# Attention with a token softmax: first softmax spans of 2, 2 and 4 groups, and value products two groups ahead at the start

**Profiler page.** One profiled execution on the slowest core, in us unless ns is written; L12 is line 12 of the kernel. 1 busy time (PEld: TensorE's weight loads), 2 busy tenths in 40 slices (PEclk: granted clock), 3 DMA queues, 4 the chain that ended last, 5 costly groups with the idle time before them and its releaser, 6 DMA issues.

```text
span 452.4 us, 13507 instructions; the slowest of 8 cores (450.0 to 452.4 us)
## 1 busy us (share of the span) xinstructions
PE 422.2 (93%) x4800; PEld 358.7 (79%) x4800; DVE 365.5 (81%) x827; ACT 390.4 (86%) x1505; POOL 301.8 (67%) x574
## 2 busy tenths in 40 slices
PE   2588999999999999999999999999999999999974
PEld 2476788888888888888888888888888888767764
DVE  2798888988889888988888888988889888766652
ACT  2211999999999999999999999999999999899994
POOL 2722777677777777777777777777786777666641
PEclk9989999999999999999999999999999999999998
DMA  7132434434553454335653554345544433334331
GB/s 149 72 119 68 112 102 139 124 109 123 141 141 91 123 140 141 101 116 137 121 137 101 138 141 116 107 130 142 117 119 119 117 93 74 90 85 103 101 92 72
DMA packets 86659, 51.61 MB, mean 114 GB/s; under 512 B 69824, under 2 KB 70208, under 8 KB 86592
## 3 DMA queue, kind: packets, MB, share of 16 engines
q1 hardware_dynamic: 86592, 50.75, 42.7%
HBM read 17.17 MB, written 16.78 MB: 75 GB/s over the span
## 4 chain that ended last, share of the span: by engine, by line
PE 79%; ACT 12%; DVE 5%; DMA 2%; issue 1%; POOL 0%; SPq 0%; DVEq 0%
PE o_bank L491 13%; PE s_banks L466 13%; PE vru_banks L452 11%; PE t_bank L478 11%; ACT attn L265 6%; PE vru_banks L453 6%; PE qk_bank L441 6%; PE vru_banks L454 6%; PE qk_bank L442 6%; PE qk_bank L443 6%; ACT v L254 3%; ACT attn_t L259 2%; DMA x_in<-x 2%; DVE vr L337 2%; DVE xsum L329 1%
## 5 line engine op out<-in xcount | busy, mean ns | idle before, releaser
L228 POOL TENSOR_SCALAR attn<-attn,row_inv,unary 128x128 f32<-128x128 f32 x504 | 221.2, 456 | 116.9 <-DVE row_inv L356 115.6
L265 ACT ACTIVATE attn<-s_banks,neg_max 128x128 f32<-128x128 f32 x472 | 169.1, 384 | 8.5 <-DVE neg_max L350 6.9
L254 ACT COPY v<-vr 64x256 f32<-64x256 f32 x256 | 103.7, 405 | 2.3
L265 ACT ACTIVATION_READ_ACCUMULATOR attn<-s_banks,neg_max 128x1 f32 x472 | 104.5, 221 | 0.0
L217 POOL TENSOR_TENSOR x_lo<-x_in,x_hi 128x512 fp32r<-128x512 f32 x64 | 82.0, 1286 | 23.5 <-ACT x_hi L245 23.5
L452 PE MATMUL vru_banks<-wvru_hi,x_lo 128*128 128x258 f32 x240 | 81.0, 337 | 16.0 <-POOL x_lo L217 9.4
L337 DVE TENSOR_TENSOR vr<-vru_banks,bvru 128x512 f32<-128x512 f32 x120 | 82.2, 685 | 13.7 <-PE vru_banks L454 13.1
L259 ACT COPY attn_t<-t_bank 128x512 f32<-128x512 f32 x128 | 76.0, 594 | 18.2 <-PE t_bank L478 17.9
L321 DVE TENSOR_TENSOR qk<-qk_bank,offset 128x512 f32<-128x512 f32 x128 | 87.5, 684 | 2.3 <-PE qk_bank L443 2.1
L350 DVE TENSOR_REDUCE neg_max<-s_banks 128x4 f32<-128x512 f32 x118 | 75.8, 684 | 13.1 <-PE s_banks L466 13.1
L478 PE MATMUL t_bank<-ident,attn 128*128 128x128 f32 x512 | 77.8, 275 | 8.1 <-POOL attn L228 3.8
(11 more groups left out here) (54 smaller groups left out, 468.6 us busy)
## 6 DMA issues: line engine op xcount, KB each, us to landing
x_in<-x SPq DMA_DIRECT2D x64, 256.0 KB, 3.4
qk<-qk SPq DMA_DIRECT2D x128, 128.0 KB, 2.7
out<-o_sb SPq DMA_DIRECT2D x64, 256.0 KB, 3.4
wvru<-w_vru SPq DMA_DIRECT2D x1, 129.0 KB, 2.3
bvru<-b_vru SPq DMA_DIRECT2D x1, 129.0 KB, 7.7
wqk<-w_qk SPq DMA_DIRECT2D x1, 128.0 KB, 7.9
bqk<-b_qk SPq DMA_DIRECT2D x1, 2.0 KB, 6.5
```

What stands on the lines that cost most here:

```text
L228: last = nc.gpsimd.tensor_scalar(attn[:, c % ATTN_RING, g, b, :], attn[:, c % ATTN_RING, g, b, :], row_inv[:, c % 2, g, b:b + 1], unary[:, ...
L254: last = nc.scalar.copy(v[half(h), t % V_RING, g, :, :], vr[half(g), t % VR_RING, h, :, :])
L265: last = nc.scalar.activation(attn[:, c % ATTN_RING, g, b, :], score_banks(c)[:, g * BANK + b * N:g * BANK + (b + 1) * N], ACT.Exp, bias=n ...
```

**Starting point.**

| | before |
|---|---|
| time, three runs (us) | 454.56, 456.38, 500.96; median 456.38 |
| span of the profiled execution, slowest core (us) | 452.4 (the 8 cores: 450.0 to 452.4) |
| PE busy | 422.2 us, 93% |
| VectorE (DVE) busy | 365.5 us, 81% |
| ScalarE (ACT) busy | 390.4 us, 86% |
| GpSimd (POOL) busy | 301.8 us, 67% |
| share of the chain that ended last | PE 79%, ACT 12%, DVE 5%, DMA 2% |

**Computes.**

```python
# inputs: (2048, 128 tokens, 128); 2 heads
unary_weight = softmax(inputs @ unary_w.T + unary_b, axis=1).reshape(bs * n_head, -1, 1)
query = (inputs @ wq_w.T + wq_b).reshape(bs * n_head, -1, dph)     # key, value alike
mu_query = query - query.mean(axis=1, keepdims=True)               # mu_key alike
pair_weight = softmax(einsum('bnd,bmd->bnm', mu_query, mu_key) / sqrt(dph), axis=2)
output = ((unary_weight + pair_weight) @ value).reshape(bs, -1, attn_dim)
output = output + inputs @ res_w.T + res_b
```

**Modification.** The softmax spans have sizes 2, 2, 4, 8, 8, ... The loop begins at slot -3, not -9. Slots -2 to 1 compute the values of one group each (groups 0 to 3), slots 2 to 7 those of two groups each (groups 4 to 15), and from slot 8 on it is one group per slot, eight ahead, as before. The bias row comes in as one partition and a product with a column of ones spreads it; the query weights are scaled and rounded on ScalarE; the factor 1/N of the mean has moved into the instruction that makes the offsets; the order of the first loads is another one.

```diff
+    SIZES = [2, 2, 4] + [SPAN] * (GROUPS // SPAN - 1)
+    STARTS = [sum(SIZES[:k]) for k in range(len(SIZES))]
-        FIRST = -SPAN - 1
+        AHEAD = 2
+        FIRST = -AHEAD - 1
+        def values_of(s):
+            if s < 2:
+                return [s + 2] if s >= -AHEAD else []
+            if s < SPAN:
+                return [2 * s, 2 * s + 1]
+            return [s + SPAN] if exists(s + SPAN) else []
...
 # loads (sync)
             sp.dma_start(wvru[:, :], w_vru).then_inc(wvru_loaded, DMA)
             load(0)
-            sp.dma_start(bvru[:, :], b_vru.partition_broadcast(F)).then_inc(bvru_loaded, DMA)
-            for t in range(1, 4):
-                load(t)
-            sp.dma_start(wqk[:, :, :], w_qk).then_inc(qk_weights_loaded, DMA)
-            sp.dma_start(bqk[:, :, :], b_qk).then_inc(qk_weights_loaded, DMA)
-            for t in range(4, X_RING):
-                load(t)
+            sp.dma_start(wqk[:, :, :], w_qk).then_inc(wqk_loaded, DMA)
+            load(1)
+            sp.dma_start(b_row[:, :], b_vru.unsqueeze(0)).then_inc(b_row_loaded, DMA)
+            sp.dma_start(bqk[:, :, :], b_qk).then_inc(bqk_loaded, DMA)
+            for t in range(2, X_RING):
+                load(t)
...
 # scalar, in the slot loop
+                if s == FIRST:
+                    act.wait_ge(wqk_loaded, DMA)
+                    nc.scalar.mul(wqk[:, QUERY, :], wqk[:, QUERY, :], INV_SQRT).then_inc(wq_scaled, 1)
+                    act.wait_ge(wq_scaled, 1)
+                    nc.scalar.copy(wqk_hi[:, :, :], wqk[:, :, :]).then_inc(wqk_hi_ready, 1)
...
 # vector, constants(), now called in slot -2 ahead of the first values, not at the end of slot -7
-                nc.vector.tensor_scalar(wqk[:, QUERY, :], wqk[:, QUERY, :], INV_SQRT, None, ALU.mult).then_inc(constant_step, 1)
-                nc.vector.tensor_copy(wqk_hi[:, :, :], wqk[:, :, :]).then_inc(constant_step, 1)
-                nc.vector.tensor_scalar(w_mean[:, :, :, :], w_mean[:, :, :, :], 1.0 / N, None, ALU.mult).then_inc(constants_ready, 1)
+                dve.wait_ge(b_turned, 1)
+                nc.vector.tensor_copy(bvru[:, :], qk_bank[:, 0:VRU]).then_inc(bvru_ready, 1)
...
 # tensor
+            nc.tensor.matmul(qk_bank[:, 0:VRU], ones[:, :], b_row[:, :], start=True, stop=True).then_inc(b_turned, 1)
             pe.wait_ge(wvru_lo_ready, 1)
...
             for s in range(FIRST, LAST):
+                pieces = [(u, pair) for u in values_of(s) for pair in range(2)]
                 if exists(c):
                     scores(c)
-                if exists(u):
-                    values(u, 0)
+                if pieces:
+                    values(*pieces[0])
...             # span start: turn the logits; second slot of a span: turn the softmax back
                 if exists(s):
                     project(s, QUERY)
                 if exists(t):
                     turn_attn(t, 0)
+                if len(pieces) == 4:
+                    values(*pieces[1])
                 if exists(d):
                     weighted(d)
-                if exists(u):
-                    values(u, 1)
+                if pieces:
+                    values(*pieces[len(pieces) // 2])
                 if exists(s):
                     project(s, KEY)
...             # last slot ahead of a span: the means' product
                 if exists(t):
                     turn_attn(t, 1)
+                if len(pieces) == 4:
+                    values(*pieces[3])
```

More of the change, by code:

```diff
@@ L79, in attention_kernel @@
         bvru = sb("bvru", [F, VRU])
+        ones = sb("ones", [1, F])
+        b_row = sb("b_row", [1, VRU])
         x_in = sb("x_in", [E, X_RING, GROUP, F])
@@ L138, in attention_kernel, with place, size, starts @@
         DMA = 16
-        CONSTANTS = 4
+        CONSTANTS = 5
         SHARED = 2
-        FIRST = -SPAN - 1
+        AHEAD = 2
+        FIRST = -AHEAD - 1
         LAST = GROUPS + 4
         def span(t):
-            return t // SPAN + 1
+            return sum(start <= t for start in STARTS)
+        def place(t):
+            return t - STARTS[span(t) - 1]
+        def size(t):
+            return SIZES[span(t) - 1]
+        def starts(s):
+            return exists(s) and place(s) == 0
+        def second(s):
+            return exists(s) and place(s) == 1
+        def next_span(s):
+            return s + 1 if starts(s + 1) else None
+        def values_of(s):
[4 more added lines that the diff above has]
+            return [s + SPAN] if exists(s + SPAN) else []
         def lanes(t):
-            return slice(t % SPAN * GROUP, (t % SPAN + 1) * GROUP)
+            return slice(place(t) * GROUP, (place(t) + 1) * GROUP)
+        def offsets(t):
+            return offset[:, 0:2 * NH * size(t) * GROUP].rearrange("p (w g b) -> p w g b", w=2, g=NH)
         def half(i):
@@ L154, in value_banks @@
         def value_banks(u, pair):
-            return s_banks if u < SPAN and pair == 1 else vru_banks
+            return s_banks if u < AHEAD and pair == 1 else vru_banks
         def score_banks(c):
@@ L199, in _ @@
                                  qk[half(0), s % QK_RING, :, :, 2, :]).then_inc(qk_crossed[s % QK_RING], DMA)
[L200 to L204, removed]
+                for u in values_of(s):
+                    if exists(u + X_RING):
+                        sp.wait_ge(lo_ready, u + 1)
+                        sp.wait_ge(xsum_ready, u + 1)
+                        load(u + X_RING)
             for r in range(OUT_RING):
@@ L220, in weights @@
             def weights(c):
-                if c % SPAN == 0:
+                if starts(c):
                     pool.wait_ge(unary_copied, span(c))
@@ L226, in weights @@
                     for b in range(GROUP):
-                        at = c % SPAN * GROUP + b
+                        at = place(c) * GROUP + b
                         last = nc.gpsimd.tensor_scalar(
                             attn[:, c % ATTN_RING, g, b, :], attn[:, c % ATTN_RING, g, b, :],
-                            row_inv[:, c % 2, g, b:b + 1], unary[:, c // SPAN % 2, g, at:at + 1], ALU.mult, ALU.add)
+                            row_inv[:, c % 2, g, b:b + 1], unary[:, span(c) % 2, g, at:at + 1], ALU.mult, ALU.add)
                     last.then_inc(attn_ready, 1)
             for s in range(FIRST, LAST):
-                if exists(s + SPAN + 1):
-                    low_part(s + SPAN + 1)
+                for a in values_of(s + 1):
+                    low_part(a)
                 if exists(s - 2):
@@ L283, in _ @@
                     exponentials(c, 1)
-                if s % SPAN == 0 and exists(s):
+                if starts(s):
+                    n = size(s) * GROUP
                     act.wait_ge(u_max_ready, span(s))
                     for h in range(NH):
-                        nc.scalar.activation(u_exp[:, h, :], span_bank[0:SPAN_BS, h * F:(h + 1) * F], ACT.Exp,
-                                             bias=u_neg_max[:, h:h + 1], scale=1.0,
-                                             accum_out=u_sum[:, h:h + 1]).then_inc(u_exp_done, 1)
+                        nc.scalar.activation(u_exp[0:n, h, :], span_bank[0:n, h * F:(h + 1) * F], ACT.Exp,
+                                             bias=u_neg_max[0:n, h:h + 1], scale=1.0,
+                                             accum_out=u_sum[0:n, h:h + 1]).then_inc(u_exp_done, 1)
         @block.vector
@@ L313, in constants @@
                 nc.vector.tensor_scalar(b_centred[:, KEY:], b_centred[:, KEY:], 1.0 / NH, None, ALU.mult).then_inc(constants_ready, 1)
-                dve.wait_ge(constant_step, 2 + 1 + NH)
+                dve.wait_ge(wq_scaled, 1)
+                for r in range(NH):
+                    nc.vector.tensor_tensor(w_mean[:, :, r, :], wqk[:, :, 0:DPH], wqk[:, :, DPH:A], ALU.add).then_inc(constants_ready, 1)
+                dve.wait_ge(wqk_hi_ready, 1)
                 nc.vector.tensor_tensor(wqk_lo[:, :, :], wqk[:, :, :], wqk_hi[:, :, :].bitcast(F32), ALU.subtract).then_inc(constants_ready, 1)
-                nc.vector.tensor_scalar(w_mean[:, :, :, :], w_mean[:, :, :, :], 1.0 / N, None, ALU.mult).then_inc(constants_ready, 1)
                 dve.wait_ge(constants_ready, CONSTANTS)
+                dve.wait_ge(bvru_ready, 1)
             def centre(s, which):
@@ L328, in sums @@
                 dve.wait_ge(x_loaded[u % X_RING], DMA * (u // X_RING + 1))
-                nc.vector.tensor_reduce(xsum[:, u // SPAN % 2, :, lanes(u)].rearrange("p g b -> p b g"),
+                nc.vector.tensor_reduce(xsum[:, span(u) % 2, :, lanes(u)].rearrange("p g b -> p b g"),
                                         x_in[:, u % X_RING, :, :].rearrange("p b (g f) -> p b g f", g=NH),
@@ L341, in values @@
                     ALU.add)
-                at = u % SPAN * GROUP + 2 * pair
+                at = place(u) * GROUP + 2 * pair
                 nc.vector.tensor_tensor(
-                    u_logit[:, u // SPAN % 2, at:at + 2, :], by_bank[:, :, VR:VRU],
```

(109 more changed lines are left out.)

24 lines of the change are left out of this document (12 added, 12 removed).

**After the run.** Change in run time: +0.62%.

| | before | after |
|---|---|---|
| time, median (us) | 455.47 (4 runs) | 458.35 (4 runs, 457.67 to 459.0) |
| ratio to before, 95% interval | | 1.0062 (1.0039 to 1.0084) |
| span of the profiled execution, slowest core (us) | 452.4 | 456.6 (the 8 cores: 450.4 to 456.6) |
| mean span of all cores over the timed executions (us) | 451.1 (23 executions on the chip of the experiments) | 454.6 |

A forecast was written before the change was run, and what follows sets the result against it. The prediction took TensorE to bound full slots and VectorE's preparation the start. From 455 us, -19.7 (earlier start) + 11.2 (moved values) + 2 (span starts) + 1.2 (waits), about -5.3, gave 449.5 us, range 444.5 to 453.5.

The forecast's parts named there:

- 14.4 us given back in the first slots: Forecast cost of the change: 11.2 us for six groups' values, 2 us for two span starts, 1.2 us for late evictions.
- TensorE is the limit in the full slots, and one group of values costs it 1.86 us there: In a full slot TensorE is busy for all 6.27 us, VectorE for 5.35; each group moved in adds 1.86 us.
- a second slot for nearly full, 6.58 of 6.70 us: Slot 3 before the change was taken as nearly full, 6.58 of 6.70 us, so little added work hides there.
- the query product of slot 0 would come 19.7 us earlier, at 15.5 us: Before slot 0: dropping six lead slots, the spread-row wait and two 1.3 us VectorE steps gains about 19.7 us.
- the 11.2 us that I had for the products: In slots 2 to 7: six groups' values moved to where TensorE is the limit, 1.86 us each, cost 11.2 us.
- the 2 us for the span starts: Two more span starts add transposes and a product for the mean, about 1 us each, 2 us.
- 0.2 us of waits per double slot, 1.2 us in all: In six slots: late evictions make value pieces wait for the previous piece's bank, 0.2 us per slot, 1.2 us.
- VectorE's busy sum with TensorE's, 7.5 with 8.1 us: Per slot with two groups' values: VectorE's 5.35 us plus about 2.1 us stays under TensorE's 8.1 us.
- The chance of 0.72 for a change within 2%: Forecast chances for the whole time: 0.25 faster by over 2%, 0.72 within 2%, 0.03 slower.
- The way to the other side that I named: Late evictions stretch double slots to 9.5 us, not 8.3; short spans' softmax stalls TensorE 4 us each: 462 us; slower, chance 0.03.

**Why the prediction was wrong.**

The forecast was 449.5 us, a gain of 5.3 us over 455, from a start 19.7 us earlier and 14.4 us given back in the first slots. The kernel took 458.35 us against 455.47 us.

**The main cause of the measured outcome.** Six groups' values were moved from lead slots (slots that only prepare values ahead of the first query product), where each cost 1.9 to 2.1 us and VectorE was the limit, into slots where each cost 2.9 us in the mean (slots 2 to 7 took 55.4 us with the move and 38.3 without it, 17.2 us for six groups). Undoing that move alone (values eight groups ahead again, short spans and new preparation kept) brought 458.35 us down to 455.06 us and the mean span of the cores from 454.6 to 449.4 us. The two added span starts (the token softmax and the means, taken anew for each span of groups) are the second cost: taking them away as well brought 451.08 us and a mean span of 446.6 us. So the kernel lies 2.9 us over the one before because the new preparation gained 4.5 us and these two parts cost 7.3 us: in mean span 5.2 us for the move and 2.8 us for the span starts, in the time of the slowest core 3.3 and 4.0 us. Even with no wait at all the move could bring hardly anything: the products of one group take TensorE 1.86 us in a slot that it already fills, and the lead slot that was dropped is 1.92 us. An overlap that fills a busy engine buys no time. Leaving out 5.8 us of these products in the changed kernel shortened the six slots by 5.5 us, which shows that they were paid for almost in full.

**Right: TensorE is the limit in the full slots, and one group of values costs it 1.86 us there.** In a full slot of before it was busy for 6.27 of 6.27 us, and the kernel with 5.8 us of products left out confirms the price. The forecast also took a second slot for nearly full, 6.58 of 6.70 us; that window was not the slot, which is 5.53 us long with 5.44 us busy, and the conclusion stands.

**Right in direction, off in size: the query product of slot 0 would come 19.7 us earlier, at 15.5 us.** It came at 16.2 us in the mean of the cores and at 17.7 us on the one profiled as slowest, with before at 33.7 and 35.2: 17.5 us. The forecast had the weights and the values of two groups done on VectorE by 14 us; on the core profiled as slowest the weights took it until 11.7 us and these values until 16.4 us. About 2 us of that are steps with two inputs that ran slowly beside GpSimd (below), and the values of the second group waited 1.1 us more for TensorE. What I did not do was to divide this gain. 4.6 us of it come from the preparation and the order of loads, which the preparation alone also brings, with 451.08 us in all; only about 12.6 us come from the six lead slots. Had I set those 12.6 us beside the 11.2 us that I had for the products in the same sum, the move would have stood there as worth about one us at best, and with the 2 us for the span starts as a loss.

**The step that failed: 0.2 us of waits per double slot, 1.2 us in all.** A double slot is one of slots 2 to 7, where the values of two groups are computed in four pieces of two batches. By the busy times of TensorE its waits in slots 2 to 7 were 7.05 us (core 5 of the changed kernel) against 0.7 us before (core 4), 6.3 us more. So slots 2 to 7 became 19.3 us longer, not 14.4. By the runs: 11.2 us are the products by their rows; 2.0 us are the two added span starts (slots 2 to 7 at 38.3 us with them and 36.3 without), as forecast; 3.7 us are waits behind the second group's sum, which went when VectorE took that sum later in the slot (55.4 to 51.7 us). The 2.4 us that remain lie mostly in slots 2 and 3, where with the sum taken late TensorE still idles 1.5 and 1.4 us: value pieces follow each other there with no other product between them, and each waits up to 0.94 us until VectorE has emptied the bank of the one before. That the late sum did not remove these waits is measured; a run that removes them was not made.

I had compared VectorE's busy sum with TensorE's, 7.5 with 8.1 us, and taken the difference as room. But VectorE works in the order of its queue: two sums of 0.6 us and two maxima stand before the eviction that frees the bank for the next product, and TensorE idled 0.75 us there in slot 4 and 0.62 us in slots 6 and 7.

**How the numbers add up.** The forecast said -5.3 us and the measurement says +2.9 us, 8.2 us apart. Of these, 2.2 us are the start that came less early (17.5 for 19.7), 4.9 us the longer slots (19.3 for 14.4). The last 1.1 us arise after slot 8 or in the step from the mean of the cores to the slowest one, and no run separates them. The chance of 0.72 for a change within 2% came true, but by luck: the two large terms, the start and the slots, nearly cancel, and the sign was missed.

**The way to the other side that I named** (late evictions and softmax stalls, 462 us) had the right first half: double slots of 9.2 us in the mean, where it said 9.5, although in the first two of them the evictions were late for want of other work and not behind sums. Its second half, 4 us of stall for each short span, was wrong: both together cost 2 us in the slots and 4 us in time. I had named the late evictions, which happened, and given the slower side a chance of 0.03.

**Not settled.** The time counts the slowest core. The late sum shortened the mean span by 2.9 us and the time by 0.9 us, and the short spans added 2.8 us to the mean and 4.0 us to the time. The low stretches of the clock, which fall on some cores and not on others, may be part of that; how much was not measured. The cores already lie apart when slot 2 begins: 23.3 to 27.4 us in the changed kernel, 40.7 to 43.8 us in the one before, and 23.3 to 29.5 us with the late sum.

**What to carry to other kernels.**

Before work is moved out of a lead or tail stage, put its price there, by that stage's own limit, beside its price where it goes: here 1.9 us of VectorE against 1.9 us of a TensorE with no idle time, plus new waits. Time the parts of a change apart: a preparation worth 4.5 us was hidden under two other parts that cost 7. Where an engine gets more work in a slot, ask which instruction frees the next buffer and what stands before it in that queue, not whether its busy sum still fits.

**What the runs showed of the hardware.**

**VectorE beside GpSimd.** The steps that prepare the weights took three to four times as long while GpSimd subtracted. VectorE and then GpSimd on core 1 of after:

```profile
8.75 1.56 DVE L356 TENSOR_TENSOR w_mean<-wqk 128x128 f32<-128x128 f32 x2
10.24 1.49 DVE L358 TENSOR_TENSOR wqk_lo<-wqk,wqk_hi 128x256 fp32r<-128x256 f32 x1
11.76 0.69 DVE L380 TENSOR_TENSOR vr<-vru_banks,bvru 128x512 f32<-128x512 f32 x1
```

```profile
8.83 2.61 POOL L255 TENSOR_TENSOR x_lo<-x_in,x_hi 128x512 fp32r<-128x512 f32 x2 [0.27 <-ACT x_hi L283]
```

The second step took 1.49 us here, and in the kernel before, where GpSimd was idle at that moment, the same subtraction took 0.41 us; the two w_mean steps 1.56 us and 0.48 us. The eviction behind them, which has one input in PSUM, kept its 0.69 us. The Trainium skill, GPSIMD Engine Reference, Specifications, says that GpSimd's interfaces to SBUF are shared with VectorE and contend with VectorE instructions that have two SBUF inputs or run in a two-port mode; the trace agrees, and these rows are its price here, about 2 us of the start. The second step ended at 11.73 us, 0.3 us after GpSimd's two subtractions (11.44 us), as if it had waited for them; no run here tests that. In the kernel before, steps with one input were slow there too: scaling the 128x128 query weights took 1.32 us while GpSimd subtracted, and scaling the 128x256 w_mean took 0.28 us once GpSimd had stopped. So part of the two 1.3 us steps that the change took off VectorE was this slowness and not their work.

**The clock in the first slots.** TensorE's granted clock fell to its lower level (1.2 of 2.4 GHz) in the stretch after a wait of 1.57 us for the softmax on core 1 of after, and again after two waits of 0.9 us; on core 2 the waits were the same (1.59, 0.93 and 0.94 us) and it read the upper level in every window. So the length of the waits alone does not decide. Windows of 5 us, the column before the last two is the granted clock, core 1 first:

```profile
20.00:25.00 5.00, 3.32 (x15) 2.64 (x15) 3.62 (x10) 1.49 (x3) 5.00 (x4) 0.81 0.46 105
...
30.00:35.00 5.00, 3.13 (x16) 2.62 (x15) 3.25 (x9) 4.99 (x24) 1.74 (x4) 0.83 0.32 74
```

```profile
20.00:25.00 5.00, 4.85 (x39) 4.22 (x40) 3.96 (x10) 0.00 (x0) 2.33 (x2) 1.00 0.35 90
...
30.00:35.00 5.00, 4.15 (x35) 3.21 (x34) 4.33 (x11) 1.92 (x5) 3.02 (x8) 1.00 0.22 47
```

Slot 2 took 9.66 us on core 1 and 8.63 us on core 2. Slot 8 began at 83.3 and 78.3 us, but 2.8 us of these 5.0 were there at the first query product (17.45 and 14.61 us) and so ahead of these falls. From 10 to 15 us the granted clock of core 1 reads 1.00 too, but there it can't be taken at its word: value products of 258 columns start 0.21 us apart near 14 us and 0.12 us apart in slot 6. The Trainium skill, TensorE: Matmul & The Clock Gate, Part 1, says that the low clock is the default state and that activity releases it; the falls after waits on core 1 agree with that. No run here was made to price it.
